# State-space layers: where TensorE issues the third and fourth step products

### What is the reference?

```python
dbc = jnp.einsum('bld,ed->ble', xc, W_x[i])
delta, Bm, Cm = jnp.split(dbc, [rk, rk + n], axis=-1)          # 64, 16, 16
delta = jax.nn.softplus(jnp.einsum('blr,dr->bld', delta, W_dt[i]) + b_dt[i])
A = -jnp.exp(A_log[i])
deltaA = jnp.exp(delta[..., None] * A)
BX = (delta * xc)[..., None] * Bm[:, :, None, :]
_, hs = jax.lax.associative_scan(combine, (deltaA, BX), axis=1)
y = jnp.einsum('bldn,bln->bld', hs, Cm) + D[i] * xc
out = jnp.einsum('bld,ed->ble', y * _silu(z), W_out[i])
x = x + out
```

### What was edited?

In step 14 TensorE's queue held D2 and D3 ahead of the sums of unit 12; now it holds them behind. D0 and D1 stay where they were, behind the sums of step 12. What each instruction computes, the order of the PSUM banks and the queues of all other engines are the same. It happens in seven of the eight rounds.

```diff
@@ -1745,9 +1745,6 @@
                         if u == AT["pY1"]:
                             pm_conv(pe, m + 1, 1)
                             pm_conv(pe, m + 1, 0)
-                        for c in (2, 3):
-                            if u == AT["pD"][c]:
-                                pm_dt(pe, m + 1, c)
                     if UNITS * m + u >= LAG_R:
                         pm_reduce(pe, UNITS * m + u - LAG_R)
                     for c in range(CD - 1):
@@ -1756,7 +1753,7 @@
                     if m + 1 < ROUNDS:
                         if u == AT["pB"]:
                             pm_dbc(pe, m + 1)
-                        for c in (0, 1):
+                        for c in range(CD):
                             if u == AT["pD"][c]:
                                 pm_dt(pe, m + 1, c)
```

### Where does the old version spend its time?

One profiled execution on the slowest core, in us unless ns is written; L12 is line 12 of the kernel. 1 busy time (PEld: TensorE's weight loads), 2 busy tenths in 40 slices (PEclk: granted clock), 3 DMA queues, 4 the chain that ended last, 5 costly groups with the idle time before them and its releaser, 6 DMA issues.

```text
span 1269.1 us, 19550 instructions
## 1 busy us (share of the span) xinstructions
PE 1101.1 (87%) x6960; PEld 724.8 (57%) x6960; DVE 1027.9 (81%) x1605; ACT 851.7 (67%) x1889; POOL 774.7 (61%) x635
## 2 busy tenths in 40 slices
PE   7798888888849989889989899899998488999886
PEld 3555555444326566565655665666656456666655
DVE  3567777666699999999899999999998885766567
ACT  1455555655477878778688777897686437888854
POOL 5101111100379989899899898998998952554202
PEclk8899999997969999998999999999999789999976
DMA  7000002000420510503305007023051012100000
GB/s 214 13 13 13 12 13 74 2 1 3 146 102 1 213 42 4 206 18 117 138 1 204 22 2 252 1 101 125 1 208 34 1 39 64 34 18 17 2 1 27
DMA packets 22149, 79.26 MB, mean 62 GB/s; under 512 B 4935, under 2 KB 8847, under 8 KB 21138
## 3 DMA queue, kind: packets, MB, share of 16 engines
q1 hardware_dynamic: 22054, 78.02, 18.0%
HBM read 76.77 MB, written 1.24 MB: 61 GB/s over the span
## 4 chain that ended last, share of the span: by engine, by line
PE 29%; DVE 28%; POOL 20%; ACT 13%; issue 8%; DMA 1%; SPq 0%; DVEq 0%; POOLq 0%; ACTq 0%
PE ps L681 25%; POOL arena L2071 12%; DVE ps L2140 10%; POOL arena L2083 5%; ACT L676 4%; DVE arena L2145 4%; PE ps L750 3%; ACT ps L1939 3%; DVE arena L2143 3%; DVE hstat L1220 2%; DVE arena L1196 1%; POOL arena L2060 1%; ACT arena L1905 1%; ACT arena L942 1%; DMA arena<-in_exb 1%
## 5 line engine op out<-in xcount | busy, mean ns | idle before, releaser
L681 PE MATMUL ps<-arena 128*32 128x100 f32 (+12 forms) x3442 | 563.3, 383 | 56.5 <-ACT arena L1905 15.9
L2071 POOL TENSOR_TENSOR arena<-arena 128x1600 f32<-128x1600 f32 x128 | 457.3, 3592 | 18.0 <-DVE ps L2140 9.7
L681 PEld LDWEIGHTS ps<-arena 128*32 128x32 f32 (+9 forms) x3442 | 284.9, 146 | 274.6 <-issue 110.4
L1939 ACT ACTIVATE ps<-arena 128x400 f32<-128x400 f32 x512 | 283.4, 589 | 151.0 <-DVE arena L2143 106.2
L2140 DVE TENSOR_TENSOR_SCAN ps<-ps,arena 128x800 f32<-128x800 f32 x176 | 320.6, 1822 | 21.2 <-ACT ps L1939 13.5
L648 POOL TENSOR_SCALAR stat<-stat 100x1 f32<-100x1 f32 (+1 forms) x43 | 8.4, 196 | 417.8 <-DVE stat L627 417.0
L1625 PE MATMUL ps<-ident,arena 128*100 128x128 f32 x1536 | 194.6, 285 | 34.4 <-POOL arena L2083 32.3
L1625 PEld LDWEIGHTS ps<-ident,arena 128*100 128x100 f32 x1536 | 176.5, 134 | 58.2 <-POOL arena L2083 37.2
L2143 DVE TENSOR_TENSOR arena<-ps,arena 128x800 f32<-128x800 f32 x176 | 174.5, 991 | 6.0
L2083 POOL TENSOR_TENSOR arena<-arena 128x1600 f32<-128x1600 f32 x40 | 143.4, 3585 | 17.5 <-DVE arena L2145 17.5
L2145 DVE TENSOR_TENSOR_SCAN arena<-ps,arena 128x800 f32<-128x800 f32 x80 | 140.4, 1804 | 6.9 <-ACT ps L1939 6.9
(11 more groups left out here) (211 smaller groups left out, 1140.7 us busy)
## 6 DMA issues: line engine op xcount, KB each, us to landing
arena<-bc_scratch SPq DMA_DIRECT2D x64, 800.0 KB, 6.3
arena<-in_ctxT SPq DMA_DIRECT2D x16, 361.0 KB, 4.0
arena<-in_w_in SPq DMA_DIRECT2D x4, 1024.0 KB, 4.9
arena<-in_expT SPq DMA_DIRECT2D x1, 2048.0 KB, 13.0
arena<-in_w_out SPq DMA_DIRECT2D x4, 512.0 KB, 3.5
arena<-in_mask SPq DMA_DIRECT2D x8, 141.0 KB
arena<-in_xT SPq DMA_DIRECT2D x2, 400.0 KB, 4.1
x_tok<-in_x_tok SPq DMA_DIRECT2D x1, 800.0 KB
```

The source lines that it names most:

```text
L681: return nc.tensor.matmul(outp, lhsT, rhs, start=first, stop=last)
L1939: last = nc.scalar.activation(psf[:, half_at(k) + j * GT:half_at(k) + (j + 1) * GT], delta[g][:, c], ACT.Exp, scale=aneg[:, l % 2, n:n + 1])
L2071: nc.gpsimd.tensor_tensor(bx[:, unit % BX].rearrange("p (j t) -> p j t", j=SEGMENT), bbc[:, nq].rearrange("p (j t) -> p j t", j=SEGMENT), ...
```

### What were the times without the change?

| | |
|---|---|
| median of three runs | 1266.38 us (1265.89 to 1266.97) |
| profiled execution | 1270.83 us |
| its span | 1269.1 us |
| mean granted TensorE clock | 0.938 |
| TensorE busy | 1101.1 us (87%) |
| VectorE busy | 1027.9 us (81%) |
| ScalarE busy | 851.7 us (67%) |
| GpSimd busy | 774.7 us (61%) |
| chain that ended last | TensorE 29%, VectorE 28%, GpSimd 20%, ScalarE 13%, issue 8% |

### What was predicted before the run?

ScalarE was taken to set the end around the change. Signalling at 0.7 us plus low-clock excess of 5.5 us made 6.2 us; likeliest time 1272.5 us, range 1266.5 to 1281.

### Did it help?

The edit cost 0.98% of the run time.

The changed kernel took 1277.58 us (median; 1275.64 to 1282.02), the kernel before on the same chip 1266.14 us: 11.4 us more, ratio 1.0098 with a 95% interval of 1.0073 to 1.0122. The profiled execution of the changed kernel took 1276.72 us with a span of 1275.0 us. Its mean granted TensorE clock, 0.938, is that of the trace before, but a mean over the whole run does not show single rounds: in the first 100 us, where both kernels do the same, it was 0.95 and before 0.88. Lines behind the edit stand three lower than in the kernel before: the softplus is L1902, the exponentials L1936, GpSimd's product by C L2080.

What follows compares the result with a forecast made beforehand.

Steps and rivals of the forecast that it cites:

- The place of the loss: Third and fourth step products, five microseconds ahead of need before, just meet ScalarE's need at full clock, late at low clock.
- No sum gained: Sums of unit 12 start at 511.87 us either way, after GpSimd ends at 511.73; no sum is gained.
- Cost at full clock: Signalling before ScalarE's softplus loses 0.1 us per round, seven rounds, 0.7 us.
- Excess at the lower clock: Sums and products below full clock in three of seven rounds: 2.7 us worst, perhaps 1.3 in two others, about 5.5.
- one more such round: One extra low-clock round, likelier from TensorE's unbroken idle time, added less what an earlier start gives back.
- of over three microseconds: TensorE's idle time in one piece before the sums, formerly broken up by products, making a lower clock likelier in other rounds.
- Nobody waited soon: In the kernel before, only the sums of unit 12 were late at low clock, and nobody waited soon.
- The way to a faster kernel: Low clock leaves this stretch, products meet need, one round's late sums are saved: about 1264 us; faster by over 0.2%: 0.06.

### Why the prediction held in direction and was short in size

Main cause: with the third and fourth step products queued behind the sums of unit 12, ScalarE, which sets the end there, waits for GpSimd, the sums and the products; in six of seven rounds TensorE ran these sums at its lower clock, in part or wholly, and the seven waits came to 12.07 us. With the same order but TensorE kept at work in the wait ahead of the sums, the clock stayed full, the waits were 0.27 us at most, and the kernel took 1263.75 us against 1266.31 us for the kernel before on that chip, no measurable difference (ratio 0.9985, 0.9953 to 1.0017). The kernel before took 1266.14 us beside 1277.58 us of the changed one.

How a wait turns into time, in all five traces in which the third step product is awaited behind the sums. A round of the kernel before, undisturbed, took 84.4 us (425.24 to 509.61 us between two first softplus). Six rounds make 506.4 us, and to that comes what ScalarE waited for the third product in the first six rounds. The stage is the time from the first softplus of the first round to that of the seventh; in the kernel before it was 508.25 us, with no such wait:

| kernel | waits, us | 506.4 + waits | stage measured |
|---|---|---|---|
| changed | 10.38 | 516.8 | 516.68 |
| changed, second trace | 10.49 | 516.9 | 516.79 |
| changed, wait filled | 1.20 | 507.6 | 507.46 |
| changed, filled, 1 us more ahead of the products | 6.35 | 512.8 | 512.64 |
| products issued both ahead and behind | 11.23 | 517.6 | 517.47 |

Within the stage every microsecond is paid, to 0.2 us, whether the lower clock or idle passes make it.

- **The place of the loss: right.** The prediction said that the products lay ahead of need before, that behind the sums they would just meet it at full clock, and that ScalarE would wait when the clock was low. In such a round (504 to 520 us) the chain of waits now runs through GpSimd, the sums and the products (12 passes in 6.17 us) before it comes to ScalarE, where it had run through ScalarE alone.
- **No sum gained: right.** It said that the sums would start no earlier. They started 0.14 us after GpSimd's product, as before.
- **Cost at full clock: small, as said, but mis-sized.** It put 0.1 us a round. The one such round of the changed kernel had 0.20 us; with the wait filled six rounds had 0.21 to 0.27 us and one none, 1.47 us in seven rounds against 0.7.
- **Excess at the lower clock: the step that fell short.** It put 5.5 us: 2.7 in one round and 1.3 in two, and one more such round cancelled against an earlier start. Measured were six low rounds, with waits of 1.41 to 3.22 us, together 11.87 us. The count did most of it: six rounds, where the sum charged three. The size was nearer, 2.0 us a round for some 1.8: 3.22 us in the worst for 2.7, and 1.41 to 1.96 us in the others for 1.3. The three low rounds of the kernel before had sums of 5.66, 4.09 and 4.62 us against 2.92, so 1.2 to 2.7 us over could be read there. The count was a guess. The wait "of over three microseconds" behind that guess came in three rounds of seven (3.35, 3.36 and 3.36 us); in the others it was 2.45 to 2.95 us, three of them low as well.
- **"Nobody waited soon" in the kernel before: not quite.** A late sum there moved neither softplus, but the work queued on TensorE behind it ended late, and VectorE's output product waited. Timeline of the kernel before, an undisturbed round and the one whose sums took 5.66 us:

```profile
531.57 0.57 DVE L2158 TENSOR_TENSOR arena<-ps,arena 128x400 f32<-128x400 f32 x1 [0.83 <-PE ps L681]
...
617.69 0.57 DVE L2158 TENSOR_TENSOR arena<-ps,arena 128x400 f32<-128x400 f32 x1 [2.54 <-PE ps L681]
```

  The second is 1.7 us longer, and that round took 86.1 us. The other two low rounds of this trace, with sums of 4.09 and 4.62 us, cost nothing. In a second trace of the kernel before three of four low rounds cost this (sums of 5.23, 5.39 and 5.55 us; the one of 4.64 us did not). So the change adds the waits less what the kernel before pays already: 12.07 - 1.7 = 10.4 us in the first pair of traces, 12.14 - 5.1 = 7.0 us in the second, where the changed kernel waited 12.14 us. The traces bear this out, from the first softplus of the first round to the same output product of VectorE behind the seventh. Timelines of the kernel before and of the changed kernel:

```profile
1016.54 0.57 DVE L2158 TENSOR_TENSOR arena<-ps,arena 128x400 f32<-128x400 f32 x1 [0.69 <-PE ps L1648]
```

```profile
1022.64 0.57 DVE L2155 TENSOR_TENSOR arena<-ps,arena 128x400 f32<-128x400 f32 x1 [0.77 <-PE ps L1648]
```

  These are 1016.54 - 425.24 = 591.30 us and 1022.64 - 421.15 = 601.49 us, 10.2 us apart; in the second traces 594.47 and 601.52 us, 7.0 us apart. The interval of the measured ratio is 9.2 to 15.4 us. What is missing up to the 11.4 us stays open: whole launches also differ ahead of these rounds, where the first softplus came anywhere between 419.36 and 428.42 us in traces whose instructions up to there are the same.
- **The way to a faster kernel, the low clock moving out of these rounds: did not come.** It did come when the wait was filled, and then gave no gain that can be measured.

Why the clock was low. TensorE stood idle 2.45 to 3.36 us in one piece ahead of the sums of the changed kernel, and in six rounds of seven passes behind ran at 1.2 GHz; with idle work in that wait, which left at most 1.39 us before the sums, in none. So filling the wait keeps the clock up in this order, but a wait of this length is not needed for a low clock: in the kernel before TensorE waited only 1.32 to 1.76 us ahead of the third and fourth step products, and three and four rounds were low; with the idle work put behind these products two of seven still had a low stretch. Nor was the clock always low when the sums began. Stretches of the first of these rounds in the changed kernel, whose sums start at 422.93 us:

```profile
422.00:424.00 2.00, 1.07 (x3) 0.68 (x4) 1.97 (x2) 1.97 (x3) 2.00 (x2) 1.00 0.90 330
424.00:426.00 2.00, 2.00 (x5) 1.03 (x4) 1.41 (x2) 1.98 (x5) 2.00 (x1) 0.55 0.88 246
```

The granted clock was 1.00 through the wait and fell with the sums under way. The Trainium skill, "TensorE: Matmul & The Clock Gate", section "HAM oscillation — how this bites in real kernels", describes a kernel whose waits for data are longer than its bursts of work, so that the clock gate falls back in each wait and each next burst starts slow. The trace agrees with that in part: read in stretches of a quarter microsecond, the clock fell some 0.5 to 0.75 us ahead of the sums in three rounds, in three only some 0.25 to 1.25 us behind their start, and in the sixth of the seven, with a wait of 2.89 us, not at all, and the sums took 2.92 us. Whether taking the products out from ahead of the sums made the low clock more frequent is not settled: three and four rounds in two traces of the kernel before, six and six in two of the changed one, but five with the products on both sides. What the traces show is what a low round costs in either order: 1.41 to 3.22 us in the changed kernel, nothing or 1.7 us in the kernel before.

### What carries over to other kernels?

A product that the critical engine will need stays ahead of work that waits for a slow producer, even when behind it it would arrive just in time: what is just on time at full clock is late at the lower clock, and here each late microsecond was paid. When an arrival is weighed, work it out at both clock levels, for all the work that the move puts in series, and allow for more low rounds than one trace shows: the kernel before had three in one trace and four in another, the changed kernel six in both. The test for such a cause is cheap: idle passes in the wait, which must end before the awaited data comes, for the same passes in the kernel before stood in the sums' way and it took 1270.31 us against 1266.31 us. Filling alone is no guarantee of the full clock: two rounds there were low all the same.

### What did the runs show of the hardware?

The granted clock had two levels in these rounds, 0.50 and 1.00. In stretches of a quarter microsecond around the sums a value between them stood only at the two ends of each low time, where a stretch holds both. The passes came 0.67 us and 0.34 us apart, or about 4 and 8 in 2 us. The Trainium skill, "TensorE: Matmul & The Clock Gate", section "Part 1: The HAM clock gate (the "warmup" mystery)", states that only these two levels were measured in three kernels, and the traces here agree.

The pattern of low rounds of the changed kernel came back in a second trace: waits of 1.41, 1.96, 3.22, 1.92, 1.67, 0.20, 1.69 us and of 1.45, 1.91, 3.26, 1.94, 1.69, 0.24, 1.65 us. Nor did the length of the wait alone decide: the sixth round kept its full clock after 2.89 us (2.93 in the second trace), the first lost it after 2.45 us (2.49).
